# Projections of ten tiles placed behind the attention, and feed-forward operands turned by transposing DMA

**Trace summary.** How to read it: one execution, slowest core, us unless ns; L and a number is a source line. 1 busy time by engine, 2 the same in 40 slices (tenths; PEclk the granted TensorE clock), 3 DMA queues, 4 the chain that set the end, 5 groups by cost and what they waited for, 6 DMA issues and landing times.

```text
span 1537.0 us, 23601 instructions
## 1 busy us (share of the span) xinstructions
PE 1400.3 (91%) x9968; PEld 836.7 (54%) x9968; DVE 691.8 (45%) x908; ACT 494.8 (32%) x969; POOL 715.5 (47%) x547
## 2 busy tenths in 40 slices
PE   6249999999999999997678799999999999999998
PEld 5136777777777776664444444444444444444443
DVE  2833444445544444425754334555453444344310
ACT  5024556665555665543233311111011111010100
POOL 1000344344444434205675546877776666486500
PEclk9669999999999999998798999999999999999999
DMA  8997666777777776665322120111110011111000
GB/s 309 363 345 255 251 250 249 261 275 275 275 273 254 271 258 246 255 218 207 137 83 82 55 110 1 55 56 55 55 55 31 25 55 55 55 55 55 28 28 28
DMA packets 90841, 240.15 MB, mean 156 GB/s; under 512 B 12400, under 2 KB 12400, under 8 KB 78320
## 3 DMA queue, kind: packets, MB, share of 16 engines
q1 hardware_dynamic: 90736, 238.64, 42.0%
HBM read 205.06 MB, written 33.55 MB: 155 GB/s over the span
## 4 chain that ended last, share of the span: by engine, by line
PE 70%; POOL 11%; DVE 7%; DMA 4%; ACT 3%; SPq 3%; issue 2%; POOLq 0%; ACTq 0%
PE bank L442 14%; PE pv L542 10%; PE pv L543 10%; PE pv L544 10%; PE sums L487 7%; PE pv L520 6%; PE pv L498 5%; PE pv L442 5%; POOL prod L1021 2%; POOL prod L1017 2%; POOL prod L1028 2%; SPq L331 1%; DMA arena<-L_attn_Wq 1%; POOL x_buf L1054 1%; POOL x_buf L1059 1%
## 5 line engine op out<-in xcount | busy, mean ns | idle before, releaser
L542 PE MATMUL pv<-arena,turned 128*128 128x512 f16 x1024 | 392.3, 383 | 6.7 <-DVE arena L844 4.2
L543 PE MATMUL pv<-arena,turned 128*128 128x512 f16 x1024 | 391.6, 382 | 0.0
L544 PE MATMUL pv<-arena,wqkv 128*128 128x512 f16 x1024 | 391.4, 382 | 0.0
L1028 POOL TENSOR_TENSOR prod<-prod,qkv 128x1024 f32<-128x1024 f32 x64 | 150.9, 2358 | 285.3 <-DVE den L802 285.3
L442 PE MATMUL bank<-ident,arena 128*128 128x128 f32 x1604 | 206.7, 284 | 72.9 <-DMA arena<-ctx 46.6
L442 PEld LDWEIGHTS bank<-ident,arena 128*128 128x128 f32 x1604 | 177.2, 143 | 105.1 <-DMA arena<-ctx 46.8
L601 ACT COPY arena<-bank 128x512 f32<-128x512 f32 x353 | 181.0, 633 | 147.7 <-PE bank L442 147.4
L802 DVE TENSOR_REDUCE den<-prod 128x16 f32<-128x1024 f32 x64 | 77.9, 1217 | 266.4 <-ACT prod L630 266.4
L1017 POOL TENSOR_TENSOR prod<-qkv 128x1024 f32<-128x1024 f32 x64 | 126.6, 1978 | 96.7 <-DVE top L794 96.7
L542 PEld LDWEIGHTS pv<-arena,turned 128*128 128x128 f16 x1024 | 101.0, 99 | 127.9 <-issue 6.6
L544 PEld LDWEIGHTS pv<-arena,wqkv 128*128 128x128 f16 x1024 | 101.0, 99 | 123.5 <-issue 4.6
(11 more groups left out here) (81 smaller groups left out, 1563.3 us busy)
## 6 DMA issues: line engine op xcount, KB each, us to landing
arena<-ctx SPq DMA_DIRECT2D x256, 512.0 KB, 10.8
x_buf<-x SPq DMA_DIRECT2D x16, 1024.0 KB, 4.8
arena<-L_attn_Wq SPq DMA_DIRECT2D x16, 1024.0 KB, 7.7
x_scratch<-x_buf SPq DMA_DIRECT2D x16, 1024.0 KB, 12.6
x_buf<-x_scratch SPq DMA_DIRECT2D x16, 1024.0 KB, 4.7
out<-x_buf SPq DMA_DIRECT2D x16, 1024.0 KB, 3.8
arena<-L_ffn_weight_q SPq DMA_DIRECT2D x12, 1024.0 KB, 5.8
xn<-L_ffn_weight_q SPq DMA_DIRECT2D x2, 1024.0 KB, 5.8
```

The lines of the kernel that those rows point to most:

```text
L542: nc.tensor.matmul(y, x_high[p][:, c, :], w_high[d][:, c, :], start=(c == 0), stop=False)
L543: nc.tensor.matmul(y, x_low[p][:, c, :], w_high[d][:, c, :], start=False, stop=False)
L544: mm = nc.tensor.matmul(y, x_small[p][:, c, :], w_low[d][:, c, :], start=False, stop=(c == DC - 1))
L1028: nc.gpsimd.tensor_tensor(S, S, qkv[:, m, 2 * DH:3 * DH].unsqueeze(1).broadcast_to((P, DS, DH)), ALU.mult).then_inc(weighted_ready, 1)
```

**Starting point.**

| what | before |
|---|---|
| median of three runs | 1534.23 us (1533.57 to 1539.26) |
| the profiled execution's own time, its span | 1538.72 us, 1537.0 us |
| PE (TensorE matmul) busy | 1400.3 us, 91% of the span |
| PEld (weight load, beside PE) busy | 836.7 us, 54% |
| DVE (VectorE) busy | 691.8 us, 45% |
| ACT (ScalarE) busy | 494.8 us, 32% |
| POOL (GpSimd) busy | 715.5 us, 47% |
| granted TensorE clock, mean | 0.964 of full speed |
| transfers | 240.15 MB, 156 GB/s mean |

**Task.**

```python
x = x + softmax(ln(x) @ ctx^T) @ ctx                       # per sequence, 257 keys
q = ln(x) @ Wq + bq  (64 x 32 heads);  k, v = ln(x) @ Wk + bk, ln(x) @ Wv + bv   (64 each)
x = x + broadcast(softmax(q k / 8) v over the 32 heads)    # scores [64, 64] per row, heads summed
w = q3 / 7 * (max - min) + min                             # groups of 32, 2048 x 2048
x = x + ln(x) @ w^T + bias
```

**Patch.** Tiles 0 to 5 (EARLY) are projected as before, beside the attention of the next tile. Tiles 6 to 15 (LATER) are no longer normalised, turned and projected there: after the attention their rows are loaded again from the scratch in DRAM, normalised by ScalarE, turned by TensorE and projected, alternately into two PSUM banks. Weight rows are dequantised in float32 in SBUF (VectorE scales all 16 groups, GpSimd adds the minimum), split there into float16 parts by ScalarE and VectorE, and both parts are turned into place by a transposing DMA from SyncE's queue. The feed-forward's tokens go the same way, and their normalisation moves from VectorE to ScalarE. Each product keeps 48 matmuls, but the high x low part has a PSUM bank of its own and is added by a second VectorE instruction; the scaled copy of the high part is gone. The rows in work have four places instead of six, and the remaining 40 pieces of self-attention are spread as 3, 3 and 4 per tile.

```diff
+EARLY = tuple(range(6))
+LATER = tuple(t for t in range(NT) if t not in EARLY)
+BESIDE = ((0, 0), (0, 1), (1, 0), (1, 1), (0, 2), (1, 2), (0, 3), (1, 3))
+ROW_SLOT = (1, 2, 0, 1, 2, 0, 1, 2, 0, 1, 2, 0, 3, 0, 3, 0)
...
         # SyncE
+            def load_later(n):
+                t = LATER[n]
+                if n >= 2:
+                    sp.wait_ge(bank_full, TURN["xn2", LATER[n - 2], 3] + 1)
+                else:
+                    sp.wait_ge(pv_filled, 4 * (NT - 1))
+                wait_x1_stored(sp, t)
+                sp.dma_start(later_x[n % 2], x1_dram[t * P:(t + 1) * P, :]).then_inc(later_loaded[n % 2], 16)
+            def turn_rows(t):
...
+                wait_rows_split(sp, t)
+                high, low = row_parts[s]
+                sp.dma_start_transpose(w_high[d][:, :, part], high).then_inc(w_turned[s], 16)
+                sp.dma_start_transpose(w_low[d][:, :, part], low).then_inc(w_turned[s], 16)
+            def turn_tokens(i):
...
+                wait_tokens_split(sp, i)
+                sp.dma_start_transpose(x_high[i % 2], high).then_inc(x_turned[i % 2], 16)
+                sp.dma_start_transpose(x_low[i % 2], low).then_inc(x_turned[i % 2], 16)
...
+            load_rows(2)
+            load_rows(0)
+            load_rows(1)
+            turn_tokens(0)
+            store_x1(NT - 1)
             sp.dma_start(bias_row, bias.unsqueeze(0).broadcast_to((P, D))).then_inc(bias_loaded, 16)
+            for n in range(len(LATER)):
+                if n + 2 < len(LATER):
+                    load_later(n + 2)
+                if n < 2 * TPB:
+                    turn_rows(n)
+                    load_rows(n + 3)
+                if n == 0:
+                    load_x1(1)
+            turn_tokens(1)
+            for t in range(2 * TPB, OT):
+                turn_rows(t)
...
         # TensorE
+            def product(p, d, k):
+                if k >= 4:
+                    pe.wait_ge(y_emptied, k - 3)
                 for c in range(DC):
-                    nc.tensor.matmul(y, x_high[p][:, c, :], w_high[d][:, c, :], start=(c == 0), stop=False)
-                    nc.tensor.matmul(y, x_low[p][:, c, :], w_high[d][:, c, :], start=False, stop=False)
-                    mm = nc.tensor.matmul(y, x_small[p][:, c, :], w_low[d][:, c, :], start=False,
+                    nc.tensor.matmul(high, x_high[p][:, c, :], w_high[d][:, c, :], start=(c == 0), stop=False)
+                    nc.tensor.matmul(low, x_high[p][:, c, :], w_low[d][:, c, :], start=(c == 0), stop=(c == DC - 1))
+                    mm = nc.tensor.matmul(high, x_low[p][:, c, :], w_high[d][:, c, :], start=False,
                                           stop=(c == DC - 1))
...
-                    if j == XN2_GROUP and t >= 1:
+                    if j == XN2_GROUP and t - 1 in EARLY:
                         turn_xn2(t - 1)
...
-                    if j == PROJECT_GROUP and t >= 1:
+                    if j == PROJECT_GROUP and t - 1 in EARLY:
                         project(t - 1)
...
+            turn_xn2(LATER[0])
+            pe.wait_ge(x1_ready, 4 * NT)
+            turn_xn2(LATER[1])
+            for n, t in enumerate(LATER):
+                project(t)
+                if n + 2 < len(LATER):
+                    turn_xn2(LATER[n + 2])
+            pe.wait_ge(qkv_read, NT)
+            for k, (p, d) in enumerate(BESIDE):
+                wait_block(d)
+                wait_tokens_turned(pe, p)
+                product(p, d, k)
             for i in range(2, NT):
+                wait_tokens_turned(pe, i)
                 for d in range(DB):
-                    if d == 2 and i + 1 < NT:
-                        turn_xn3(i + 1)
-                    product(i % 2, d, d, i * DB + d)
+                    product(i % 2, d, i * DB + d)
...
         # ScalarE
+            for n in range(len(LATER) - 2):
+                rows_high(n)
+                find_least(n + 3)
+                normalise_later(n + 2)
+                empty_later(n + 2)
+                if n == 5:
+                    normalise3(1)
...
         # VectorE
+            def add_residual(i, d, k):
+                dve.wait_ge(biased, i + 1)
+                dve.wait_ge(y_filled, k + 1)
                 part = x_tile[i % 3][:, d * 512:(d + 1) * 512]
+                nc.vector.tensor_tensor(part, y_high[k % 4][:], part, ALU.add).then_inc(y_added, 1)
+                dve.wait_ge(y_added, k + 1)
+                nc.vector.scalar_tensor_tensor(part, y_low[k % 4][:], 1.0 / LO, part, ALU.mult,
+                                               ALU.add).then_inc(y_emptied, 1)
```

More of the change, by code:

```diff
@@ L43 @@
 SELF_PERIODS = {t: (2 * (t - 2), 2 * (t - 2) + 1) for t in range(2, 14)}
[L44 to L47, removed]
+SELF_CUTS = tuple(24 + 10 * (n // 3) + 3 * (n % 3) for n in range(13))
+SELF_TILES = {i: tuple(range(SELF_CUTS[i - 2], SELF_CUTS[i - 1])) for i in range(2, 14)}
+ROW_SLOT = (1, 2, 0, 1, 2, 0, 1, 2, 0, 1, 2, 0, 3, 0, 3, 0)
+EARLY = tuple(range(6))
+LATER = tuple(t for t in range(NT) if t not in EARLY)
+ORDER = EARLY + LATER
+POS = {t: n for n, t in enumerate(ORDER)}
+BESIDE = ((0, 0), (0, 1), (1, 0), (1, 1), (0, 2), (1, 2), (0, 3), (1, 3))
 def slot_of(t, d):
@@ L55, in slot_use, with row_use @@
     return (4 * t + d) // SLOTS + 1
[L58 to L64, removed]
+def row_use(t):
+    return ROW_SLOT[:t + 1].count(ROW_SLOT[t])
 def turn_order():
@@ L74, in group @@
         order.extend(("keys", t, c, h) for c in range(GC * j, GC * j + GC) for h in range(2))
-    def rows(t):
-        order.extend(("rows", t, u) for u in range(4))
     tokens("xn1", 0)
@@ L93, in turn_order @@
             group(t + 1, 0)
[L94 to L109, removed]
+    for t in LATER:
+        tokens("xn2", t)
     return order
@@ L114 @@
 TURN = {name: n for n, name in enumerate(TURNS)}
-SPLIT = ("rows", "xn3", "probs")
+SPLIT = ("probs",)
 WIDE = NBANK + 3
@@ L122, in is_wide @@
     kind, t = name[0], name[1]
-    return (kind == "keys" and name[2] >= 2 * GC) or (kind == "xn1" and t >= 1) or (kind == "xn2" and t < NT - 1)
+    return (kind == "keys" and name[2] >= 2 * GC) or (kind == "xn1" and t >= 1) or (kind == "xn2" and t != LATER[0])
 def place_turns():
@@ L200, in build @@
         bn2 = sb("bn2", [P, 4, 6])
[L201 to L206, removed]
+        scalars = sb("scalars", [P, 28])
+        mv1, mv2, kext = scalars[:, 0:2], scalars[:, 2:4], scalars[:, 4:6]
+        nf1, nf2, minus_half = scalars[:, 6:12], scalars[:, 12:18], scalars[:, 18:19]
+        row = scalars[:, 20:28]
         w_stage = [arena[:, 4 * SLOT + n * D:4 * SLOT + (n + 1) * D] for n in range(4)]
+        later_x = [arena[:, 4 * SLOT + n * D:4 * SLOT + (n + 1) * D] for n in range(2)]
+        later_T = [arena[:, 4 * SLOT + n * D:4 * SLOT + (n + 1) * D].rearrange("p (c n) -> p c n", n=P)
+                   for n in (2, 3)]
         halves = arena[:].bitcast(F16)
         W_PART = DC * 512
-        W_HOME = (2, 0, 1, 3)
         def w_block(d, low):
-            start = W_HOME[d] * 2 * W_PART + low * W_PART
+            start = d * 2 * W_PART + low * W_PART
             return halves[:, start:start + W_PART].rearrange("p (c n) -> p c n", n=512)
@@ L235, in build @@
         scores = sums[:, 0:ROW]
-        qkv_sums = pv[0][:, 0:NW]
+        qkv_sums = [pv[0][:, 0:NW], sums[:, 0:NW]]
         bank = [psum(f"bank{n}") for n in range(NBANK)] + pv[1:4]
+        y_high = [pv[(k + 1) % 4] for k in range(4)]
+        y_low = [sums, bank[0], bank[1], bank[2]]
         consts_ready = sem("consts_ready")
@@ L284, in build @@
         rng_loaded = sem("rng_loaded")
[L285 to L289, removed]
-        w_ready = sem("w_ready")
-        high_ready = sem("high_ready")
-        small_ready = sem("small_ready")
+        later_loaded = [sem(f"later_loaded{n}") for n in range(2)]
+        step_ready = sem("step_ready")
+        least_made = sem("least_made")
+        rows_loaded = [sem(f"rows_loaded{n}") for n in range(4)]
+        scaled = sem("scaled")
+        w_ready = sem("w_ready")
+        w_high_made = sem("w_high_made")
+        w_low_made = sem("w_low_made")
+        w_turned = [sem(f"w_turned{n}") for n in range(4)]
+        x_high_made = sem("x_high_made")
+        x_low_made = sem("x_low_made")
+        x_turned = [sem(f"x_turned{n}") for n in range(2)]
         bias_loaded = sem("bias_loaded")
@@ L302, in build, with wait_rows_split, wait_rows_turned, wait_tokens_split @@
         y_filled = sem("y_filled")
+        y_added = sem("y_added")
         y_emptied = sem("y_emptied")
         out_stored = [sem(f"out_stored{n}") for n in range(3)]
[L306 to L313, removed]
+        def wait_rows_split(eng, t):
+            eng.wait_ge(w_high_made, t + 1)
+            eng.wait_ge(w_low_made, t + 1)
+        def wait_rows_turned(eng, t):
+            eng.wait_ge(w_turned[ROW_SLOT[t]], 32 * row_use(t))
+        def wait_tokens_split(eng, i):
+            eng.wait_ge(x_high_made, i + 1)
```

(240 more changed lines are left out.)

314 lines of the change are left out of this document (132 added, 182 removed).

**Outcome.** The edit hardly moved the run time (-0.34%).

The changed kernel takes 1530.64 us (1527.70 to 1534.03), beside 1535.38 us of the kernel before, twelve runs each. The ratio is 0.9966, with a 95% interval of 0.9954 to 0.9977: faster by a third of a per cent. The prediction said 1435 us, in a range of 1395 to 1500.

What follows compares the result with a forecast made beforehand. TensorE was taken to set the time in all three stages: 1534 less 53 (attention), 15 (preparation) and 38 (feed-forward) gives 1428, called 1435 us for waits not seen, range 1395 to 1500.

Steps and rivals of the forecast that it cites:

- The attention, forecast 53 us shorter: Attention: nine projections and their transposes leave TensorE, 63 us, of which 53 us were counted as gain.
- waits for keys: Attention: the transfers' share grows from 0.69 to about 0.83, so some of these come back; 53 us counted of 63.
- The feed-forward, forecast 38 us shorter: Feed-forward: token transposes go, 28.8 us with 12.7 us idle; the second addition fits VectorE; about 38 us gained.
- The preparation, forecast at 192 us: Preparation of weights: 63 us of projections return, weight-row transposes and idle time go; 192 us, 15 less than before.
- about 177 us: Preparation of weights: TensorE's work there, with VectorE, ScalarE and GpSimd running beside it at about 80 to 110 us each.
- with some 15 us of waits: Preparation of weights: the waits allowed on top of TensorE's work of about 177 us, giving 192 us.
- The strongest way to the other side: Preparation: 36 transposing transfers in one queue, at 10 us each 360 us, total about 1600 us; chance of slower 0.11.
- break-even: Preparation: time per transposing transfer at which the change would gain nothing, put near 8 us each.

**Why the prediction was wrong.**

**The main cause.** The time hardly moved because the preparation of weights gave back 79 of the 88 us that the attention and the feed-forward won: it grew from 207 to 286 us, and TensorE waited 103 us of these. Of the waits 58 us lie beside the ten moved projections, nearly all for tiles that are loaded again over the same queue as the weights. There each block of weight rows passed one after the other through a load, the scaling, the split and the issue of two transposing transfers, about 15 us a block, because VectorE's list put the scaling of block n + 2 ahead of the split of block n, and the load of block n + 2 stood on the queue behind the transfers of block n - 1. A second loop of the same length, through the reload of a projected tile, set the pace of the first four blocks. The runs that changed only order show it: with the split put first the kernel took 1520.3 us in place of 1530.6, and with the reload of the projected tiles issued one block earlier as well, 1501.5 us, with the same transfers and the same matmuls; TensorE's waits for the reloaded tiles fell from 53.5 to 25.0 us. Order is shown to cost these 29 us. Another 31.9 us are one wait for the last weight blocks, behind the projections; it stayed at 31.4 and 30.7 us in the two runs.

**The attention, forecast 53 us shorter: right in size.** It ended 51 us earlier. The period fell from 40.9 to 35.2 us, with the DMA engines' share at 0.77, where about 0.83 was forecast. The forecast kept some 10 us for waits for keys. TensorE's waits up to the last scores grew by 11 us, from 6.4 to 17.1, but not one was for a block of keys: 6.7 us were for VectorE's normalisation and 5.1 us for the loads of the last key rows.

```profile
PE bank L514 <- DVE xn L837: 6.7, 7, 1.0
PE bank L514 <- DMA klast<-ctx: 5.1, 6, 1.9
```

**The feed-forward, forecast 38 us shorter: right.** It took 588 us in place of 625. TensorE is busy 581.9 of 587 us there, and the second addition per product cost nothing that shows.

**The preparation, forecast at 192 us, that is 15 us shorter: wrong.** It took 286 us. The work of TensorE in it was sized well, 182.5 us against "about 177 us". The step that failed is "with some 15 us of waits": TensorE waited 103 us. I had added up each engine's busy time over the rows, 80 to 110 us, and let the sums run beside TensorE. That holds only if a block's steps overlap with the next block's, and the order of the engines' lists and of the queue forbade it. Sixteen blocks at 15 us would be 240 us, an estimate. About 8 of the 15 us were to be had from the kernel before, where a load landed in 5.8 us and a scaling took 2.3 to 2.6 us; the 4 to 6 us in which SyncE issues the two transposing transfers of a block no row before showed. Some 10 us of the waits lie ahead of the last tile's weighing: TensorE waited 9.0 us there in place of 3.0, as VectorE's list has the statistics of the first feed-forward tile ahead of that tile's softmax. This was read from the trace alone.

**The strongest way to the other side, slow transposing transfers: right in part.** They landed in 3.9 to 5.0 us (medians) and most held SyncE for 1.6 to 3.6 us, below the 8 us at which I had put break-even. With plain copies of the same bytes in their place the kernel took 1526.1 us, 5 us less: copying costs about as much as transposing. But the transfers fill the queue. Once the order was open the 16 DMA engines were 0.95 busy beside the projections, and leaving out the low parts of the weights, 16 transfers, brought the time from 1501.5 to 1474.6 us, or 1.7 us a transfer. The Trainium skill's page "DMA: Bandwidth & Descriptors", section "Latency and other measured facts", gives an effective 261 GB/s for a transposing transfer with a non-contiguous middle dimension, measured on one kernel; by it 512 KB would take 2.0 us, an estimate. The 1.7 us that each left-out transfer saved here agree roughly.

**The two halves of the change.** The transposing transfers alone, with the projections left beside the attention, took 1558.5 us, 22 us more than before: the preparation of 255 us cost more than the feed-forward won. Moving the projections then took 28 us off, 1558.5 to 1530.6. The attention ended 51 us earlier by it, and the preparation grew by 31 us, from 255 to 286, for 74 us more of TensorE's work: the larger part of that work fell into time in which TensorE was waiting anyway. That the projections' matmuls were the cost is ruled out as well by the kernel with all but one matmul of each of the ten projections left out, which took 1522.9 us, 8 us less for 44 us less work.

**What stays open.** Both orders with the low parts' transfers left out still leave 1475 us, 40 us above the forecast. In that run TensorE waits 16.6 us once for the last weight blocks. The last four share two places, so that the load of the last one stands behind the transfers of the one that had its place; a third place, or another order for those four blocks, was not tried. So the 31.9 us wait of the changed kernel is explained from its list and trace, and only its fall with fewer transfers is shown.

**What to carry to other kernels.**

Where work moves into a stage that already waits, don't size the stage by busy sums: follow one block through every engine's list and through the transfer queue, and see which step of another block each step stands behind. If the loop closes through a load, its latency is paid once per block, and an in-order queue that carries both the loads and the outgoing transfers closes it easily. Engine time that moves into such a stage can cost less than itself (74 us of it lengthened the stage by 31 us here), while the same stage can eat what a change wins elsewhere.

**What the runs showed of the hardware.**

Turning 128 x 2048 float16 inside SBUF by a transposing transfer cost about the same as copying the same bytes in 256-byte pieces. The weights' transfers landed in 3.9 to 4.8 us, their copies in 5.8 to 6.1 us; the tokens' in 4.0 us, their copies in 3.6 us (medians). SyncE was held 1.6 to 3.6 us by most of the weights' transposing transfers, and 5 to 8.5 us by some that had two loads of 1 MB ahead. A plain copy mostly held it about 0.6 to 1.3 us, but then the load of 1 MB behind two copies held it 2.9 us in place of 0.9. With both orders changed the DMA engines were 0.95 busy beside the projections at 249 GB/s; in the attention of the changed kernel they were 0.77 busy at 280 GB/s. So a byte of the first mix kept them busy about 1.4 times as long.

VectorE's split from SBUF and GpSimd's elementwise work seem to hold each other up. In the feed-forward the split of a tile's tokens took 4.23 us on average, where the same instruction took 2.28 us at 825 us, with GpSimd idle; and GpSimd's addition of the bias, which begins while the split runs, took 5.97 us, where it had taken 4.07 us in the kernel before (there VectorE split the tokens out of PSUM). Each lost about 1.9 us. In one such place the split starts at 1079.35 us beside a product of GpSimd that ends 2.1 us later, and ends 2.2 us after that, as if each waited for the other's instruction. These means are of the changed kernel from 940 to 1527 us; no run isolated it, and TensorE hid it.

```profile
L1146 POOL TENSOR_TENSOR x_buf<-x_buf,klast 128x2048 f32<-128x2048 f32 x13 | 77.6, 5971 | 2.2 <-ACT xn L718 2.2
...
L961 DVE SCALAR_TENSOR_TENSOR wqkv<-wqkv,xn 128x2048 f16<-128x2048 f16 x13 | 55.0, 4230 | 65.1 <-ACT wqkv L731 65.1
```
